# Row maxima and exponentials of two chunks of heads: one instruction over a pair of PSUM banks instead of one per bank

## The diff under test

The two banks of each kind become one tensor of two banks. VectorE's maximum and ScalarE's exponential run once per pair of chunks, on 1,024 elements of each partition instead of 512. Their semaphores count pairs: TensorE signals after the odd chunk, and waits for a whole pair to be read before it writes the even chunk of the next pair.

```diff
+    def pairs(self, value):
+        return self.at(value, RING * 2)
...
-        s_bank = [bank(f"s_bank{j}") for j in range(2)]
-        st_bank = [bank(f"st_bank{j}") for j in range(2)]
+        s_pair = ctx.enter_context(nc.psum_tensor("s_pair", [P, 2 * 512], F32))
+        st_pair = ctx.enter_context(nc.psum_tensor("st_pair", [P, 2 * 512], F32))
+        s_bank = [s_pair[:, 512 * j:512 * (j + 1)] for j in range(2)]
+        st_bank = [st_pair[:, 512 * j:512 * (j + 1)] for j in range(2)]
...
             def scores(s, c):
-                wait(pe, max_done, s.chunks(NC * b + c - 1))
+                if c % 2 == 0:
+                    wait(pe, max_done, s.pairs(2 * b + c // 2))
...
-                pe.matmul(tail(s_bank[c % 2]), id_bf[:], tail_qk[:].unsqueeze(1).to_broadcast([P, CH, NT]),
-                          start=False, stop=True).then_inc(s_ready, 1)
+                mm = pe.matmul(tail(s_bank[c % 2]), id_bf[:], tail_qk[:].unsqueeze(1).to_broadcast([P, CH, NT]),
+                               start=False, stop=True)
+                if c % 2 == 1:
+                    mm.then_inc(s_ready, 1)
...
             def scores_t(s, c):
-                wait(pe, exp_done, s.chunks(NC * b + c - 1))
+                if c % 2 == 0:
+                    wait(pe, exp_done, s.pairs(2 * b + c // 2))
...
             def weighted_v(s, b, c):
-                wait(pe, exp_done, s.chunks(NC * b + c + 1))
+                wait(pe, exp_done, s.pairs(2 * b + c // 2 + 1))
...
-                        wait(act, st_ready, s.chunks(NC * b + c + 1))
-                        wait(act, pv_ready, s.chunks(NC * (b - 1) + c + 1))
-                        act.activation(probs[:, c, :], st_bank[c % 2][:], ACT.Exp,
-                                       bias=key_bias[:, b % RING:b % RING + 1], scale=D ** -0.5).then_inc(exp_done, 1)
+                        if c % 2 == 0:
+                            wait(act, st_ready, s.pairs(2 * b + c // 2 + 1))
+                            wait(act, pv_ready, s.chunks(NC * (b - 1) + c + 2))
+                            act.activation(probs[:, c:c + 2, :].rearrange("p c t -> p (c t)"), st_pair[:], ACT.Exp,
+                                           bias=key_bias[:, b % RING:b % RING + 1], scale=D ** -0.5).then_inc(exp_done, 1)
...
-            def row_max(s, c):
+            def row_max(s, pair):
                 b = s.n - LB
-                wait(dve, s_ready, s.chunks(NC * b + c + 1))
-                if c == 0:
+                wait(dve, s_ready, s.pairs(2 * b + pair + 1))
+                if pair == 0:
                     wait(dve, parts_done, s.seqs(b - 1))
-                dve.tensor_reduce(row_top[:, b % 2, CH * c:CH * c + CH],
-                                  s_bank[c % 2][:].rearrange("p (h k) -> p h k", k=P),
+                dve.tensor_reduce(row_top[:, b % 2, 2 * CH * pair:2 * CH * (pair + 1)],
+                                  s_pair[:].rearrange("p (h k) -> p h k", k=P),
                                   AX.X, ALU.max).then_inc(max_done, 1)
...
                     row_max(s, 0)
-                    row_max(s, 1)
...
-                    row_max(s, 2)
-                    row_max(s, 3)
+                    row_max(s, 1)
```

More of the change, by code:

```diff
@@ L356, in fill_stack @@
                 wait(sp, part3_done, s.seqs(G * g + 2 * tensor + 2), True)
-                wait(sp, st_ready, s.chunks(NC * G * (g - 1)), True)
+                wait(sp, st_ready, s.pairs(2 * G * (g - 1)), True)
                 for slot, m in enumerate((Q_PARTS, K_PARTS)[tensor]):
@@ L486, in tail @@
             def tail(scores_bank):
-                return scores_bank[:].rearrange("p (h t) -> p h t", h=CH)[:, :, TAIL:P]
+                return scores_bank.rearrange("p (h t) -> p h t", h=CH)[:, :, TAIL:P]
             def scores(s, c):
@@ L519, in scores_t @@
                               start=(h % CH == 0), stop=False)
-                pe.matmul(tail(st_bank[c % 2]), id_bf[:], tail_kq[:].unsqueeze(1).to_broadcast([P, CH, NT]),
-                          start=False, stop=True).then_inc(st_ready, 1)
+                mm = pe.matmul(tail(st_bank[c % 2]), id_bf[:], tail_kq[:].unsqueeze(1).to_broadcast([P, CH, NT]),
+                               start=False, stop=True)
+                if c % 2 == 1:
+                    mm.then_inc(st_ready, 1)
             def weighted_v(s, b, c):
-                wait(pe, exp_done, s.chunks(NC * b + c + 1))
+                wait(pe, exp_done, s.pairs(2 * b + c // 2 + 1))
                 if c == 0:
@@ L756, in shift_of @@
                 b = s.n - LB
-                wait(dve, max_done, s.chunks(NC * (b + 1)))
+                wait(dve, max_done, s.pairs(2 * (b + 1)))
                 wait(dve, shiftT_ready, s.seqs(b - 1))
@@ L773, in key_masks @@
                 wait(dve, ksum_ready, s.groups(g + 1))
-                wait(dve, exp_done, s.chunks(NC * G * (g - 1)))
+                wait(dve, exp_done, s.pairs(2 * G * (g - 1)))
                 dve.tensor_scalar(unmasked[:, bass.ds(s.at(G * g, RING), G)], key_sum, 0.0, None,
```

## The computation

```python
Q = relu(queries @ Wq + bq); K = relu(keys @ Wk + bk); V = relu(values @ Wv + bv)   # 128 x 128 x 256
scores = einsum('hbqd,hbkd->hbqk', Q_, K_) / d ** 0.5                               # 16 heads, d = 16
scores = where(key_masks == 0, NEG, scores); scores = where(tril == 0, NEG, scores)
attn = softmax(scores, axis=-1)
out = relu(einsum('hbqk,hbkd->hbqd', attn, V_) @ Wo + bo)
out = queries + out
return (out - out.mean(-1)) / (out.std(-1, ddof=1) + EPS)
```

## Where the time went without the edit

| what | before |
|---|---|
| time, median of 3 runs | 960.55 us (960.42 to 966.87) |
| profiled execution: its own time / its span | 968.15 us / 966.4 us |
| PE (TensorE matmul) busy | 879.6 us, 91% of the span |
| PE busy from 300 to 500 us | 196.25 us of 200.00 us |
| DVE (VectorE) busy | 706.5 us, 73% |
| ACT (ScalarE) busy | 660.6 us, 68% |
| POOL (GpSimd) busy | 576.1 us, 60% |
| DMA engines' mean busy share, 300 to 500 us | 0.90 |
| chain that ended last, by engine | PE 51%, DMA 27%, SyncE's queue 8%, ACT 3%, DVE 3% |

### One profiled run, no edit

How to read it: one execution, slowest core, us unless ns; L and a number is a source line. 1 busy time by engine, 2 the same in 40 slices (tenths; PEclk the granted TensorE clock), 3 DMA queues, 4 the chain that set the end, 5 groups by cost and what they waited for, 6 DMA issues and landing times.

```text
span 966.4 us, 35030 instructions
## 1 busy us (share of the span) xinstructions
PE 879.6 (91%) x12162; PEld 760.5 (79%) x12162; DVE 706.5 (73%) x1901; ACT 660.6 (68%) x1157; POOL 576.1 (60%) x500
## 2 busy tenths in 40 slices
PE   1679899999999999999999999999999999999862
PEld 1467788788888888888888888888888888888752
DVE  2155577777878887878778788878878788788853
ACT  2236576776767777777778677777777777777662
POOL 5754466566666665666666666665766666665112
PEclk9889999999999999999999999999999999999995
DMA  6866889988988899898888989888888999887652
GB/s 153 188 174 155 203 204 248 223 223 231 229 225 223 237 255 229 245 222 229 230 229 225 251 229 246 228 230 229 231 220 240 250 234 247 214 216 211 165 111 88
DMA packets 143648, 208.31 MB, mean 216 GB/s; under 512 B 25838, under 2 KB 61677, under 8 KB 143598
## 3 DMA queue, kind: packets, MB, share of 16 engines
q1 hardware_dynamic: 143598, 207.64, 84.3%
HBM read 68.19 MB, written 17.83 MB: 89 GB/s over the span
## 4 chain that ended last, share of the span: by engine, by line
PE 51%; DMA 27%; SPq 8%; issue 5%; ACT 3%; DVE 3%; POOL 2%; DVEq 0%; ACTq 0%; POOLq 0%
DMA den<-o_raw 12%; PE qk_bank L468 11%; DMA stack_q<-shift 10%; PE st_bank L517 8%; PE pv_bank L531 8%; PE s_bank L503 7%; PE misc_bank L572 5%; PE v_bank L482 5%; SPq L360 5%; DMA stack_k<-k_part 3%; PE st_bank L520 2%; PE s_bank L506 2%; ACT o_raw L678 1%; PE misc_bank L569 1%; ACT o_hi L670 1%
## 5 line engine op out<-in xcount | busy, mean ns | idle before, releaser
L664 ACT ACTIVATE probs<-st_bank,key_bias 128x512 f32<-128x512 f32 x512 | 325.0, 689 | 233.4 <-PE st_bank L520 233.4
L751 DVE TENSOR_REDUCE row_shift<-s_bank 128x4 f32<-128x512 f32 x512 | 329.2, 684 | 81.0 <-PE s_bank L506 78.0
L517 PE MATMUL st_bank<-stack_q,stack_k 128*128 128x128 bf16 x2048 | 177.3, 221 | 18.9 <-DMA stack_q<-shift 16.3
L517 PEld LDWEIGHTS st_bank<-stack_q,stack_k 128*128 128x128 bf16 x2048 | 128.4, 98 | 75.8 <-issue 44.0
L503 PE MATMUL s_bank<-stack_k,stack_q 126*128 126x128 bf16 x2048 | 176.8, 219 | 10.8 <-DMA stack_k<-k_part 6.3
L503 PEld LDWEIGHTS s_bank<-stack_k,stack_q 126*128 126x128 bf16 x2048 | 141.8, 98 | 15.8 <-issue 9.4
L531 PE MATMUL pv_bank<-probs,v_aug 128*32 128x128 f32 x4096 | 138.9, 276 | 0.2 <-ACT probs L664 0.2
L945 POOL TENSOR_TENSOR rest<-proj,q_part 128x512 f32<-128x512 f32 x64 | 74.3, 1162 | 83.6 <-DVE q_part L739 83.6
L953 POOL TENSOR_TENSOR q_part<-rest,q_part 128x512 bf16<-128x512 f32 x64 | 74.9, 1170 | 82.2 <-DVE q_part L744 82.2
L962 POOL TENSOR_TENSOR o_all<-o_all,recip_all 128x256 f32<-128x256 f32 x128 | 93.7, 735 | 49.2 <-DMA recip_all<-recip_dram 49.1
L945 POOL TENSOR_TENSOR rest<-proj,k_part 128x512 f32<-128x512 f32 x64 | 74.6, 1165 | 80.7 <-DVE k_part L739 80.7
(11 more groups left out here) (93 smaller groups left out, 1948.7 us busy)
## 6 DMA issues: line engine op xcount, KB each, us to landing
stack_q<-q_part SPq DMA_DIRECT2D x192, 256.0 KB, 5.7
stack_k<-k_part SPq DMA_DIRECT2D x192, 256.0 KB, 5.4
xT_raw<-xT SPq DMA_DIRECT2D x32, 512.0 KB, 4.2
cT_raw<-cT SPq DMA_DIRECT2D x32, 512.0 KB, 6.0
x_rows<-x SPq DMA_DIRECT2D x32, 512.0 KB, 5.6
o_all<-o_raw SPq DMA_DIRECT2D x128, 128.0 KB, 4.6
recip_all<-recip_dram SPq DMA_DIRECT2D x128, 128.0 KB, 2.8
out<-z SPq DMA_DIRECT2D x32, 512.0 KB, 3.1
```

The costliest lines, as they stand in the source:

```text
L517: pe.matmul(st_bank[c % 2][:, (h % CH) * P:(h % CH + 1) * P], stack_k[g % 2][:, h, tok(b)], stack_q[g % 2][:, h, tok(b)], start=(h % CH == ...
L664: act.activation(probs[:, c, :], st_bank[c % 2][:], ACT.Exp, bias=key_bias[:, b % RING:b % RING + 1], scale=D ** -0.5).then_inc(exp_done, 1)
L751: dve.tensor_reduce(row_top[:, b % 2, CH * c:CH * c + CH], s_bank[c % 2][:].rearrange("p (h k) -> p h k", k=P), AX.X, ALU.max).then_inc(ma ...
```

## A guess before measuring

TensorE, busy 196.25 of 200 us in the middle, was taken to bound the kernel. To 960.5 us came 3.5 us, from 2 to 4 us of remaining waits and about 1 us in the last slots: 964 us, range 957 to 973.

## Timing with the edit

Change in run time: +0.97%.

The changed kernel takes 972.98 us (median of 12 runs, 968.36 to 987.03) where the kernel before takes 963.54 us (median of 12 runs, 956.94 to 971.68). The ratio is 1.0097, 95% interval 1.0065 to 1.0129: about 9 us slower. One of the changed kernel's runs, 987.03 us, was in the slow state; it counts in the median and the range and not in the ratio. Executions of the kernel before differ by up to 15 us, and the two that were profiled happen to have nearly the same span, 966.4 us before and 966.6 us after: the changed kernel's execution came to slot 25 at 170.7 us and the other at 175.1 us, and it lost the difference again behind it. So the spans say nothing of the change, and the traces are read stage by stage.

A forecast was written before the change was run, and what follows sets the result against it.

The forecast's parts named there:

- time freed on ScalarE and VectorE is worth almost nothing: Whole kernel: about 40 to 50 us less busy time on each engine hardly shows, since both mostly wait for TensorE.
- what a pair saves: Each pair of exponentials or maxima: merging saves some 0.15 to 0.2 us, 256 times on each engine.
- ends about 0.1 us later: Each pair: reading starts 0.29 us later, after the second chunk, and ends about 0.1 us later than two instructions did.
- the cost is TensorE waiting for banks: Slots behind the reciprocals: up to 15 us of new waiting, mostly absorbed by waits for the shift's DMA, 2 to 4 left.
- about 1 us in the last nine slots: Last nine slots, where no projection separates the pairs: the coarser handover costs about 1 us.
- The strongest way to the other side: At the shift: a lighter VectorE reaches it earlier and removes half of TensorE's 16.3 us DMA waits, for 953 us.

The follow-up runs named there:

- late start alone: Against the kernel before, the first reader of a pair waits until TensorE has written both chunks; instructions and release stay one per bank: 971.76 us, ratio 1.0086.
- late release alone: Against the kernel before, only TensorE waits until both banks of a pair have been read; instructions stay one per bank: 965.68 us, ratio 1.0012.

## Afterwards

### Why the prediction came out as it did

The time, 972.98 us, lies inside the predicted range of 957 to 973 by its last 0.02 us, and that is luck: the predicted 964 was 9 us too low, 3 of them because the three runs that it started from had a median of 960.55 where twelve have 963.54, and the measured loss is 9.4 us where 3.5 were forecast. The direction was right, and the mechanism that was given the cost was the wrong one.

**Main cause: late start.** One instruction over two banks can't begin until TensorE has written both. In slot 133, one of the last, the maxima began 0.30 us later into the slot (1.38 us instead of 1.08), and the work that VectorE does behind them in program order moved back with them. With nothing changed but that the readers wait for the second chunk, two instructions per pair and banks given back one by one, the kernel was slower by 0.86% (0.57 to 1.16), and the whole change by 0.97% (0.65 to 1.29).

**Right: time freed on ScalarE and VectorE is worth almost nothing.** The forecast was that the kernel is bound by TensorE, busy 91%, so that shorter exponentials and maxima hardly show. ScalarE's busy time fell from 660.6 to 622.3 us and VectorE's from 706.5 to 693.4, and the time rose. With the same handover in pairs and two instructions per pair, so without the saving, the kernel was slower by 0.74% (0.47 to 1.02), no more than with it.

**Mis-sized: what a pair saves.** The forecast was 0.15 to 0.2 us per pair on each engine. Two exponentials back to back took 1.27 us, one over the pair 1.115: 0.15 saved, as forecast. Two maxima took 1.29 us and one 1.222: 0.07 saved, less than half. The 1,024-element activation of 1.06 us that served as the measure was another operation on another engine.

**Wrong: "ends about 0.1 us later".** With 0.30 us of later start and 0.07 saved, the maxima end 0.23 us later in a slot (2.60 us after its start where it was 2.37, the median of the slots in the middle, those behind the reciprocals apart); the exponentials start 0.36 us later and end 0.21 later (1.98 us for 1.77).

**Wrong: that the cost is TensorE waiting for banks.** The forecast followed the late end to TensorE alone, to the one slot in four in which VectorE takes the reciprocals of the softmax sums ahead of the maxima, counted up to 15 us of new waits for banks there, and took 2 to 4 us to be left after TensorE's waits for the shift's DMA had absorbed the rest. In the trace of the changed kernel the waits for the maxima's banks rose from 2.7 to 3.4 us. With nothing changed but that TensorE gets a bank back only with its pair, it waited 5.2 us for the maxima's banks and 5.4 for the exponentials' (2.7 and 1.0 before), and the kernel was slower by 0.12% (between 0.17 faster and 0.41 slower). So new waits for banks were absorbed, as forecast, and leave less than was counted; little of that was done by the waits for the shift's DMA, 15.0 us there and 16.3 before.

**Wrong: "about 1 us in the last nine slots".** There, no projection of Q or K fills the time, and TensorE comes to wait for VectorE: in slot 133 for `o_lo`, the part of the output projection's operand that VectorE makes, which starts 0.23 us later, and in slot 131 for `z`, the projection's result with the residual, which VectorE computes behind the second pair of maxima; those start 0.84 us later. The two slots take 5.74 us each, where they took 5.45 and 4.96. In slot 131 the late start alone adds 0.61 us and the late release alone 0.31. With pairs everywhere but in the last slots the loss was 0.36% (0.05 to 0.66) instead of 0.97%; in the traces the slots 128 to 135 take 43.5 to 43.8 us with an early start, the late release among them, and 44.7 to 48.3 with a late one, 2.6 us more on average. The forecast charged those slots for the bank wait; most of what they pay is the delay of the work behind the pair.

**Not seen: a gain from an earlier shift.** The strongest way to the other side was a lighter VectorE that shortens TensorE's 16.3 us of waits for the shift's DMA by half. They were 15.7 us after. (Half of them taken from 960.5 us makes 952; the forecast said 953, and either lies below its own range.)

The Trainium skill, Perfetto Trace Analysis, section "Optimizing Scalar/DVE Operations", ties grouping to the engine's load: larger operations help throughput "if the engine is saturated", and where ScalarE and VectorE aren't saturated but hold others up, "breaking up instructions may allow work to be completed sooner". The traces agree: both engines were at 68 and 73% busy, and grouping made the work complete 0.2 us later per pair.

What stays open: some 3.5 us of the loss (0.36%, 0.05 to 0.66) remain with the old handover in the last slots, and the single traces of the middle differ too much from one another to place them. That TensorE's clock makes the difference is not borne out: the runs with the handover in pairs and two instructions per pair were granted 0.978 of full speed on average, as were the runs of the kernel before beside them, and took 7.5 us longer.

### What to carry to other kernels

Before two instructions on an engine with idle time are merged, set what the merged one saves (0.07 and 0.15 us here) against what its first half now waits (0.29 us, the time that TensorE takes for one chunk of scores), and follow the difference not only to the producer that wants its buffers back but through the engine's own program order, to whoever reads the next things on it. Look at the last stage by itself: slack that fillers provide in the steady state (here 1.5 us of projection between the pairs) is gone when the fillers run out. A visible wait of the busiest engine isn't yet a cost: where only the release of the banks was made later, TensorE's waits for them rose from 3.7 to 10.6 us and the time by 0.12% (between 0.17 less and 0.41 more). And one slot is not its stage: in slot 133 the longer wait for the exponentials cost nothing, in slot 131 it did.

### What the runs showed of the hardware

One instruction may read two neighbouring PSUM banks as one row of 1,024 elements on ScalarE and on VectorE; it took 1.115 us for the exponential and 1.222 us for the maxima, against 1.27 and 1.29 us for two instructions back to back. Executions of one and the same kernel on one core spread over 957 to 972 us, so that a change of 1% needed a dozen runs of each kernel, and the two profiled executions alone would have shown none.
